# Expert rows of a decoder layer: blocks of 64 rows, two experts to a tile, and a loop stepped by two tiles

## The chip, the core and the metric

One NeuronCore of a Trainium2 chip runs one program: a decoder layer on 2 sequences of 1024 tokens, 256 features, float32. The metric is the device time of one execution in microseconds (us). The core's engines run at the same time and wait for one another through semaphores: TensorE (PE, with its weight loads shown as PEld), VectorE (DVE), ScalarE (ACT), GpSimd (POOL) and SyncE (SP, which here only issues DMAs). A letter q behind an engine's name (PEldq, ACTq, POOLq) marks work of that engine's sequencer, the part that reads instructions and hands them to the engine.

## What is computed

The layer is causal attention with 16 heads, cross attention to 77 context rows, and a mixture of experts (MoE). The change lies in the last, of which this is the reference (x is normalised first and the result is added to x):

```python
n_experts, expert_size, N_HEADS = 64, 128, 4
logits = xf @ expert_sel.T                       # xf: 2048 rows of 256
sel_val, sel_idx = jax.lax.top_k(jax.nn.sigmoid(logits), N_HEADS)
gates = jnp.zeros((N, n_experts)).at[jnp.arange(N)[:, None], sel_idx].set(sel_val)
h = jnp.einsum('nd,kde->nke', xf, keys)          # keys: 64 x 256 x 128
scores = jax.nn.relu(h) * gates[:, :, None]
out = jnp.einsum('nke,kev->nv', scores, values)  # values: 64 x 128 x 256
```

Each of the 2048 tokens goes to 4 of 64 experts: 8192 assigned rows.

## The kernel before

**Stages.** Self attention, cross attention in four chunks of tokens, routing, and the MoE loop, followed by a weighted sum and the output. Routing sorts the 8192 rows by expert into `xs`, a buffer in device memory: every expert's rows begin at a multiple of 128, and POOL scatters the rows there by indirect DMAs (line 515). During self attention SP has filled `xs` with blank rows. There are `MOE_TILES` = 8192/128 + 64 = 128 tiles of 128 rows, each of one expert, which is the most that can be needed; all 128 are always worked through, the unused ones with blank rows whose results are dropped. `owner` (DVE, lines 1698 and 1699) and one product on PE give the number of each tile's expert, which DVE writes as `etile` (line 1811).

**The loop over tiles**, one tile n at a time, with the engines a tile or two apart:

- SP loads tile n of `xs` into `xin`, a ring of 8 (line 446). It waits until PE has transposed the tile that was there.
- PE, `tile_T`: two 128x128 transposes into one of two PSUM banks (line 1004).
- ACT, `tile_in`: copies that bank to `xgT` (line 1315); `keys_of`: reads the number of the next tile's expert from `etile` into a register (`value_load`, line 1309) and copies that expert's keys into `ksel` (line 1310).
- PE, `tile_keys`: `ksel` is the stationary operand, `xgT` the moving one, so the hidden values come out transposed (line 1012).
- DVE, `hidden`: the positive part, into `hT` (line 1818).
- PE, `tile_values`: reads the expert's number into a register (line 1020), then multiplies `hT` with that expert's 256 columns of `vals`, which all lie in SBUF (line 1022).
- DVE, `result`: copies the rows to `ysb`, a ring of 8 (line 1840); `destinations`, once in four tiles: four small operations that work out where the rows go (lines 1826 to 1833).
- POOL: scatters the rows of `ysb` to `yg` by an indirect DMA (line 537).

A float32 product stands in the trace as two weight loads and two matmuls, a transpose as one of each. PE, DVE, POOL and SP have the loop written out tile by tile; ACT runs a hardware loop of eight tiles and writes the last eight out. Each engine takes its instructions in the written order, so these orders set what waits behind what. A `value_load` is three instructions of the sequencer: TENSOR_LOAD (the read), FUSED_REGOPS and SEQ_ASSERT (a range check). A matmul or copy whose address hangs on the register has one more FUSED_REGOPS ahead of it.

When all scatters have landed, SP reads `yg` back in 16 pieces (line 458), DVE adds them up with the gates (line 1854) and ACT's queue stores the output.

Of the kernel before, what the change touches and what calls it, by code (L numbers as in the profile page):

```python
# [27 lines left out]
P = 128  # L28
# [28 lines left out]
MOE_TILES = BATCH * SEQ * TOPK // P + EXPERTS  # L57
# [51 lines left out]
def build_program(nc, t):  # L109
    ctx = ExitStack()  # L110
    with ctx:
# [133 lines left out]
        iota_t = sb_in(m4, "iota_t", [EXPERTS, MOE_TILES])  # L245
        iota_ee = sb_in(m4, "iota_ee", [EXPERTS, P])
        iota_j = sb_in(m4, "iota_j", [P, GROUP, TOPK])
        owner = sb_in(m4, "owner", [EXPERTS, MOE_TILES])
# [7 lines left out]
        xgT = sb_in(m3, "xgT", [P, 2, KT * P])  # L256
        ksel = sb_in(m3, "ksel", [P, 4, KT * HID])
        hT = sb_in(m3, "hT", [P, 2, P])
        ysb = sb_in(m3, "ysb", [P, RING, DIM])
        etile = sb_in(m3, "etile", [P, MOE_TILES], I32)  # L260
# [37 lines left out]
        s_t3 = sem("s_t3"); s_xg = sem("s_xg")  # L298
        s_dst = sem("s_dst"); s_dj = sem("s_dj")
# [77 lines left out]
        def _(sp):  # L377
# [69 lines left out]

            for n in range(MOE_TILES):
                if n >= RING:
                    sp.wait_ge(s_t3, n - RING + 1)  # L450
                    sp.wait_ge(s_dst, (n - RING) // GROUP + 1)
                load_tile(n)

            sp.wait_ge(s_f2, MOE_TILES)
# [89 lines left out]
        def _(pe):  # L544
# [452 lines left out]
            pe.matmul(sc[:, 1, 0:MOE_TILES], iota_ee[:], owner[:], start=True, stop=True).then_inc(s_m, 1)  # L997
            pe.wait_ge(s_map, 1)

            def tile_T(n, s, use):  # L1000
                pe.wait_ge(s_ld[s % RING], use * 16 + 16)

                for k in range(KT):
                    last = pe.transpose(tb[s % 2][:, P * k:P * (k + 1)], xin[:, s % RING, P * k:P * (k + 1)], ident[:])  # L1004
                last.then_inc(s_t3, 1)

            def tile_keys(n, s):


                pe.wait_ge(s_xg, n + 1)  # L1010
                for k in range(KT):
                    last = pe.matmul(sc[:, s % 2, 0:P], ksel[:, s % 4, HID * k:HID * (k + 1)], xgT[:, s % 2, P * k:P * (k + 1)],  # L1012
                                     start=k == 0, stop=k == KT - 1)
                last.then_inc(s_f1, 1)

            def tile_values(n, s):

                if isinstance(n, int) and n == 0:
                    pe.wait_ge(s_vals, 16)
                e = pe.value_load(etile[0:1, bass.ds(n, 1)], min_val=0, max_val=EXPERTS - 1)  # L1020
                pe.wait_ge(s_h, n + 1)
                pe.matmul(sc[:, 2 + s % 2, 0:DIM], hT[:, s % 2, :], vals[:, bass.ds(e, 1), :].rearrange("p o d -> p (o d)"),  # L1022
                          start=True, stop=True).then_inc(s_f2, 1)

            for n in range(MOE_TILES + 2):
                if n < MOE_TILES:
                    tile_T(n, n, n // RING)
                if 1 <= n <= MOE_TILES:
                    tile_keys(n - 1, n - 1)
                if n >= 2:  # L1030
                    tile_values(n - 2, n - 2)

        @block.scalar
        def _(act):
# [271 lines left out]
            act.wait_ge(s_keys, 16)  # L1306
            def keys_of(n, s):

                e = act.value_load(etile[0:1, bass.ds(n, 1)], min_val=0, max_val=EXPERTS - 1)
                act.activation(ksel[:, s % 4, :], keys[:, bass.ds(e, 1), :].rearrange("p o d -> p (o d)"), ACT.Copy)  # L1310

            def tile_in(n, s):

                act.wait_ge(s_t3, n + 1)
                act.activation(xgT[:, s % 2, :], tb[s % 2][:, 0:KT * P], ACT.Copy).then_inc(s_xg, 1)  # L1315

            keys_of(0, 0)
            with act.Fori(0, MOE_TILES // 8 - 1) as it:
                for i in range(8):
                    tile_in(it * 8 + i, i)  # L1320
                    keys_of(it * 8 + (i + 1), i + 1)
            for n in range(MOE_TILES - 8, MOE_TILES):
                tile_in(n, n)
                if n + 1 < MOE_TILES:
                    keys_of(n + 1, n + 1)
# [6 lines left out]
        def _(dve):  # L1332
# [320 lines left out]
            def tiles_used(k):  # L1653
# [3 lines left out]
                then(dve.tensor_scalar(tiles_i[:, 0], counted, float(P - 1), None, ALU.add))  # L1657
                then(dve.tensor_scalar(tiles_i[:, 1], tiles_i[:, 0], P.bit_length() - 1, None, ALU.arith_shift_right))
# [151 lines left out]
            dve.tensor_copy(etile_f[:], sc[:, 1, 0:MOE_TILES])  # L1810
            do(dve.tensor_copy(etile[:], sc[:, 1, 0:MOE_TILES]))
# [3 lines left out]
            def hidden(n, s):  # L1815

                dve.wait_ge(s_f1, n + 1)
                dve.tensor_scalar(hT[:, s % 2, :], sc[:, s % 2, 0:P], 0.0, None, ALU.max).then_inc(s_h, 1)  # L1818
# [17 lines left out]
            def result(n, s):  # L1836
                dve.wait_ge(s_f2, n + 1)
                if n >= RING:
                    dve.wait_ge(s_ys[s % RING], 16 * (n // RING))
                dve.tensor_copy(ysb[:, s % RING, :], sc[:, 2 + s % 2, 0:DIM]).then_inc(s_y, 1)  # L1840

            for n in range(MOE_TILES + 1):
                if n < MOE_TILES:
                    if n % GROUP == 0:
                        destinations(n // GROUP)
                    hidden(n, n)
# [91 lines left out]
```

## Time and profile before

| What | Value |
|---|---|
| Time, median of 3 runs (range) | 1213.56 us (1212.7 to 1218.08) |
| The profiled execution | 1214.5 us, span of its instructions 1212.7 us |
| PE, DVE, ACT, POOL busy in the span | 1032.3, 704.0, 584.7, 533.7 us |
| The MoE loop in the profiled execution | from about 1003 us to 1175 us of the span |
| Sum and output behind it | 1175 to 1212.7 us |

The shares of the whole span are means over stages with different limits. The change is in the loop of 172 us (and in the constants of routing ahead of it), so the stretch from 1003 to 1175 us is the one to read. A line of the profile names the source line, the engine, the operation, and what is written and read (out<-in); a wait names what ended it, and "issue" there is time in which the engine waited for nothing that the profile shows, such as its sequencer still being at an earlier step.

### The profile page before, as it was taken

How to read it: one execution, taken by the hardware profiler on the slowest of the kernel's cores; microseconds unless marked ns; L12 is line 12 of the kernel's file. 1: busy time of each engine (PE TensorE's matmuls, PEld its weight loads, DVE VectorE, ACT ScalarE, POOL GpSimd, SP SyncE). 2: the span in 40 equal slices, each digit the busy share in tenths (PEclk: the TensorE clock that was granted, in tenths of full speed). 3: DMA queues.
4: the chain of work that ended last, by engine and by line, in shares of the span. 5: the costliest groups of instructions: out<-in, count | busy, mean ns of one | idle time of the engine just before them, and what ended most of it. 6: DMA issues, size and time to landing. Idle time of an engine off the chain costs nothing.

```text
span 1212.7 us, 20304 instructions
## 1 busy us (share of the span) xinstructions
PE 1032.3 (85%) x6080; PEld 639.7 (53%) x6080; DVE 704.0 (58%) x1581; ACT 584.7 (48%) x1337; POOL 533.7 (44%) x470
## 2 busy tenths in 40 slices
PE   7899999997899799999999889788988619998930
PEld 4455555553554356555555545434545408887830
DVE  7755575558351656655576424665567725666638
ACT  1555655554451356555565541455555305665620
POOL 3544664455160156544664200001023775777750
PEclk9899999999899899999999989888889758999975
DMA  6021202120120221221201130070011665655527
GB/s 216 23 63 50 59 28 66 45 66 23 45 63 5 70 67 28 61 66 44 66 22 54 54 114 27 0 315 0 1 36 37 273 219 170 183 172 181 138 88 272
DMA packets 80387, 106.46 MB, mean 88 GB/s; under 512 B 12780, under 2 KB 70970, under 8 KB 79681
## 3 DMA queue, kind: packets, MB, share of 16 engines
q1 hardware_dynamic: 68800, 86.44, 22.3%
q0 software_dynamic: 9216, 17.08, 4.0%
q10 hardware_dynamic: 2304, 2.10, 0.5%
q8 instruction: 36, 0.59, 0.2%
q14 instruction: 31, 0.25, 0.1%
HBM read 84.19 MB, written 46.01 MB: 107 GB/s over the span
## 4 chain that ended last, share of the span: by engine, by line
PE 62%; DVE 15%; issue 7%; ACT 6%; DMA 4%; POOL 4%; SPq 1%; DVEq 0%; POOLq 0%; ACTq 0%
PE scores L588 12%; PE bank L626 10%; PE bank L611 8%; PE bank L556 5%; PE bank L550 4%; PE scores L760 4%; DVE nmax L1382 3%; DMA yg<-ysb,dest 3%; PE scores L1022 3%; DVE x L1854 2%; POOL xs L515 2%; PE scores L1012 2%; PE scores L592 2%; PE bank L821 2%; PE bank L840 2%
## 5 line engine op out<-in xcount | busy, mean ns | idle before, releaser
L476 POOL TENSOR_TENSOR qk<-t 32x512 f32<-32x512 f32 x248 | 314.4, 1268 | 330.9 <-DVE t L1376 288.1
L1055 ACT ACTIVATE pt<-bank 128x512 f32<-128x512 f32 (+3 forms) x320 | 148.2, 505 | 202.3 <-PE bank L611 201.9
L1382 DVE TENSOR_REDUCE nmax<-scores 128x1 f32<-128x128 f32 (+7 forms) x256 | 183.3, 753 | 99.3 <-PE scores L592 98.4
L1047 ACT ACTIVATE probs<-scores,nmax 128x128 f32<-128x128 f32 (+7 forms) x256 | 188.0, 742 | 77.6 <-DVE nmax L1382 75.3
L588 PE MATMUL scores<-qk 64*128 64x512 f32 (+3 forms) x768 | 164.2, 533 | 24.1 <-ACT probs L1047 13.6
L611 PE MATMUL bank<-ident,probs 128*128 128x128 f32 x1152 | 169.0, 279 | 16.6 <-DVE pt L1389 9.8
L611 PEld LDWEIGHTS bank<-ident,probs 128*128 128x128 f32 x1152 | 130.4, 143 | 59.6 <-issue 30.4
L537 POOL DMA_INDIRECT yg<-ysb,dest x128 | 126.1, 985 | 48.5 <-issue 27.1
L626 PE MATMUL bank<-pt,v 128*64 128x512 f32 (+3 forms) x768 | 132.8, 495 | 0.2 <-ACT pt L1055 0.2
L550 PE MATMUL bank<-xT,wbuf 128*128 128x512 f32 x256 | 120.2, 593 | 1.4 <-DVE xT L1491 1.4
L588 PEld LDWEIGHTS scores<-qk 64*128 64x128 f32 x768 | 64.9, 190 | 78.0 <-issue 47.6
L626 PEld LDWEIGHTS bank<-pt,v 128*64 128x64 f32 x768 | 52.7, 138 | 76.4 <-issue 67.9
L1022 PE MATMUL scores<-vals,hT 128*128 x256 | 80.7, 397 | 9.3 <-DVE hT L1818 8.6
L515 POOL DMA_INDIRECT xs<-x,slots x64 | 62.3, 973 | 50.0 <-DVE slots L1677 31.6
L1310 ACT ACTIVATE ksel<-keys 128x256 f32 x128 | 53.3, 417 | 55.7 <-issue 54.9
L1012 PE MATMUL scores<-xgT,ksel 128*128 128x128 f32 x512 | 79.5, 279 | 0.0
L1840 DVE COPY ysb<-scores 128x256 f32<-128x256 f32 x128 | 54.1, 423 | 38.6 <-DMA yg<-ysb,dest 21.6
L1401 DVE TENSOR_TENSOR oT<-bank,inv_b 128x512 f32 (+1 forms) x32 | 22.0, 686 | 92.2 <-PE bank L626 92.2
L1374 DVE TENSOR_TENSOR t<-bank,cos_t 128x512 f32<-128x512 f32 x64 | 44.1, 689 | 48.1 <-PE bank L550 45.7
L821 PE MATMUL bank<-ident,sx 128*77 128x128 f32 x256 | 45.6, 306 | 29.5 <-ACT ptx L1179 27.7
L1004 PE MATMUL bank<-ident,x 128*128 128x128 f32 x256 | 49.9, 278 | 22.8 <-DMA x<-xs 22.8
L1012 PEld LDWEIGHTS scores<-xgT,ksel 128*128 128x128 f32 x512 | 68.6, 195 | 0.3 <-ACT xgT L1315 0.2
(242 smaller groups left out, 1395.1 us busy)
## 6 DMA issues: line engine op xcount, KB each, us to landing
xs<-in_blank SPq DMA_DIRECT2D x16, 1056.0 KB, 6.4
x<-xs SPq DMA_DIRECT2D x128, 132.0 KB, 2.2
inv_b<-inv SPq DMA_DIRECT2D x64, 128.0 KB, 3.0
vals<-yg SPq DMA_DIRECT2D x16, 512.0 KB, 10.8
wbuf<-in_wqkv SPq DMA_DIRECT2D x16, 384.0 KB, 3.5
xb<-in_x SPq DMA_DIRECT2D x2, 1024.0 KB, 7.4
inv<-rsT SPq DMA_DIRECT2D x128, 1.0 KB
x<-xb SPq DMA_DIRECT2D x2, 1024.0 KB, 4.4
```

What stands on the lines that cost most here:

```text
L476: pool.tensor_tensor(qk[at:at + 32, u, PARTS[j] // 2, cols], t1[rows, j % 2], t2[rows, j % 2], ALU.add).then_inc(s_rot, 1)
L515: pool.indirect_dma_start(t["xs"], bass.IndirectOffsetOnAxis(ap=slots[:, c:c + 1], axis=0), x3[:, CHUNK * (k % XBUF) + i, :], None).then_i ...
L537: pool.indirect_dma_start(t["yg"], bass.IndirectOffsetOnAxis(ap=dest[:, s:s + 1], axis=0), ysb[:, s % RING, :], None, bounds_check=ASSIGNE ...
L550: last = pe.matmul(bank, wbuf[:, u, k, which * P:(which + 1) * P], xT[:, seq, k, HALF * half:HALF * (half + 1)], start=k == 0, stop=k == K ...
L588: last = pe.matmul(sc[:, score_bank(k, hh, c), 0:w], qk[rows, u, 0, k * P:(k + 1) * P], qk[rows, u, 1, c:c + w], start=True, stop=not diag)
L611: last = pe.transpose(tb[idx % 2][:, P * i:P * (i + 1)], probs[:, (2 * k + hh) % PROBS, (c + i) * P:(c + i + 1) * P], ident[:])
L626: last = pe.matmul(ob[DH * hh:DH * (hh + 1), q0:HALF], v[:, u, kt, DH * hh:DH * (hh + 1)], (pt if g else pt0)[:, hh, kt, q0:HALF], start=k ...
L1012: last = pe.matmul(sc[:, s % 2, 0:P], ksel[:, s % 4, HID * k:HID * (k + 1)], xgT[:, s % 2, P * k:P * (k + 1)], start=k == 0, stop=k == KT - 1)
L1022: pe.matmul(sc[:, 2 + s % 2, 0:DIM], hT[:, s % 2, :], vals[:, bass.ds(e, 1), :].rearrange("p o d -> p (o d)"), start=True, stop=True).then ...
L1047: act.activation(probs[:, n % PROBS, 0:(k + 1) * P], scores_of(k, hh), ACT.Exp, bias=nmax[:, n:n + 1], accum_out=rs[:, n:n + 1]).then_inc( ...
L1055: act.activation(turned(k, hh, c, n), turned_bank(idx, n), ACT.Copy).then_inc(s_ev["act"], 1)
L1382: dve.tensor_reduce(nmax[:, n:n + 1], scores_of(k, hh), axis=AX, op=ALU.max, negate=True).then_inc(s_mx, 1)
```

## The change

Experts' rows now begin at multiples of `BLOCK` = 64, so there are at most 8192/64 + 64 = 192 blocks, that is 96 tiles of 128 rows, each of two blocks whose experts can differ. `etile` has one number for each block; the destinations use it by halves of the partitions. The blank fill, the tables and `owner` follow in size.

All engines step by a duo of tiles (`DUO` = 2, 48 duos). In a duo:

- PE transposes both tiles into one whole PSUM bank, and ACT copies it to `xgT` at once (128x512).
- The first product is turned round: the stationary operands are now 64 columns of `xgT`, the moving ones the keys. The first block of a tile takes its keys straight from `keys` (address in a register), the second from a copy in `ksel` that ACT makes. The two write different halves of the partitions.
- The hidden values come out with rows on partitions, so DVE's positive part goes to `hid`, PE transposes it once for each tile (`hidden_T`) and DVE copies that to `hT` (`hidden_turned`).
- The second product: the first block's values straight from `vals`, the second's from `vsel`, which ACT copies too (`vals_of`).
- PE reads a tile's first expert number ahead of the keys and again ahead of the values, ACT a tile's second one ahead of each copy.
- ACT's hardware loop has 12 duos in its body, runs three times, and 12 duos are written out behind it. ACT also waits for the values in SBUF before it begins.

```diff
-MOE_TILES = BATCH * SEQ * TOPK // P + EXPERTS
+BLOCK = P // 2
+MOE_BLOCKS = BATCH * SEQ * TOPK // BLOCK + EXPERTS
+MOE_TILES = MOE_BLOCKS * BLOCK // P
+DUO = 2
+DUOS = MOE_TILES // DUO
...
             for n in range(MOE_TILES):
                 if n >= RING:
-                    sp.wait_ge(s_t3, n - RING + 1)
+                    sp.wait_ge(s_t3, (n - RING) // DUO + 1)
                     sp.wait_ge(s_dst, (n - RING) // GROUP + 1)
                 load_tile(n)
...
+            def first_expert(n):
+                return pe.value_load(etile[0:1, bass.ds(2 * n, 1)], min_val=0, max_val=EXPERTS - 1)
+
+            def with_keys(g):
+                if g == 0:
+                    pe.wait_ge(s_keys, 16)
+                e = [first_expert(DUO * g + i) for i in range(DUO)]
+                pe.wait_ge(s_xg, g + 1)
+                for i in range(DUO):
+                    cols = slice(HID * i, HID * (i + 1))
+                    for k in range(KT):
+                        pe.matmul(sc[0:BLOCK, g % 2, cols], xgT[:, g % 2, i, P * k:P * k + BLOCK],
+                                  keys[:, bass.ds(e[i], 1), HID * k:HID * (k + 1)].rearrange("p o d -> p (o d)"), start=k == 0, stop=k == KT - 1)
+                        last = pe.matmul(sc[BLOCK:P, g % 2, cols], xgT[:, g % 2, i, P * k + BLOCK:P * (k + 1)],
+                                         ksel[:, (DUO * g + i) % (3 * DUO), HID * k:HID * (k + 1)], start=k == 0, stop=k == KT - 1)
                 last.then_inc(s_f1, 1)
...
+            def with_values(g):
...
+                e = [first_expert(DUO * g + i) for i in range(DUO)]
+                pe.wait_ge(s_vs, DUO * (g + 1))
+                pe.wait_ge(s_ht, g + 1)
+                for i in range(DUO):
+                    cols = slice(DIM * i, DIM * (i + 1))
+                    pe.matmul(sc[0:BLOCK, 2 + g % 2, cols], hT[:, g % 2, i, 0:BLOCK], vals[:, bass.ds(e[i], 1), :].rearrange("p o d -> p (o d)"),
+                              start=True, stop=True)
+                    last = pe.matmul(sc[BLOCK:P, 2 + g % 2, cols], hT[:, g % 2, i, BLOCK:P], vsel[:, (DUO * g + i) % (4 * DUO), :], start=True, stop=True)
+                last.then_inc(s_f2, 1)
+
+            for g in range(DUOS + 3):
+                if g < DUOS:
+                    rows_in_T(g)
+                if 1 <= g <= DUOS:
+                    with_keys(g - 1)
+                if 2 <= g <= DUOS + 1:
+                    hidden_T(g - 2)
+                if g >= 3:
+                    with_values(g - 3)
...
+            def rows_in(g, s):
+                act.wait_ge(s_t3, g + 1)
+                act.activation(xgT[:, s % 2].rearrange("p i n -> p (i n)"), tb[s % 2][:], ACT.Copy).then_inc(s_xg, 1)
+
+            for i in range(DUO):
+                keys_of(i, i)
+            with act.Fori(0, DUOS // 12 - 1) as it:
+                for j in range(12):
+                    rows_in(it * 12 + j, j)
+                    for i in range(DUO):
+                        keys_of(it * (12 * DUO) + (DUO * (j + 1) + i), DUO * (j + 1) + i)
+                    for i in range(DUO):
+                        vals_of(it * (12 * DUO) + (DUO * j + i), DUO * j + i)
...
+            def result(g):
+                dve.wait_ge(s_f2, g + 1)
+                r = DUO * g % RING
+                if DUO * g >= RING:
+                    for s in range(r, r + DUO):
+                        dve.wait_ge(s_ys[s], 16 * (DUO * g // RING))
+                dve.tensor_copy(ysb[:, r:r + DUO, :].rearrange("p i d -> p (i d)"), sc[:, 2 + g % 2, :]).then_inc(s_y, DUO)
+
+            for g in range(DUOS + 2):
+                if g < DUOS:
+                    if g % (GROUP // DUO) == 0:
+                        destinations(g // (GROUP // DUO))
+                    hidden(g)
+                if 1 <= g <= DUOS:
+                    hidden_turned(g - 1)
+                if g >= 2:
+                    result(g - 2)
```

How the instructions stand on an engine: MATMUL, ACTIVATE and the like are the engine's work, TENSOR_LOAD and ISA are steps of its sequencer, `sc` is named scores and the PSUM banks bank4 to bank7. One tile on PE before (the three tiles' numbers n, n-1 and n-2 interleave, and the piece repeats):

```order
L1004 MATMUL bank5<-ident,x3 128x128 x2
L1012 MATMUL scores<-xgT,ksel 128x128 x2
L1020 TENSOR_LOAD etile
L1020 ISA x2
L1022 ISA
L1022 MATMUL scores<-vals,hT 128x256
```

There is one register read in it, behind six transposes and products of which none hangs on it.

On PE in the changed kernel, the first half of a duo's piece, from the last transposes of the rows to the first products with the keys (of eight):

```order
L1013 MATMUL bank5<-ident,x3 128x128 [waits s_ld3]
L1013 MATMUL bank5<-ident,x3 128x128
L1018 TENSOR_LOAD etile
L1018 ISA x2
L1018 TENSOR_LOAD etile
L1018 ISA x2
L1030 ISA [waits s_xg]
L1030 MATMUL scores<-keys,xgT 64x128
L1032 MATMUL scores<-ksel,xgT 64x128
```

The products with the keys had no register read ahead of them; now two stand there in a row, and of the eight products each pair has an address step (L1030 ISA) of its own.

On PE, the second half of the piece, from the transposes of the hidden values to the products with the values:

```order
L1040 MATMUL bank6<-ident,hid 128x128 [waits s_h]
L1040 MATMUL bank6<-ident,hid 128x128
L1018 TENSOR_LOAD etile
L1018 ISA x2
L1018 TENSOR_LOAD etile
L1018 ISA x2
L1052 ISA [waits s_ht,s_vs]
L1052 MATMUL scores<-vals,hT 64x256
L1054 MATMUL scores<-vsel,hT 64x256
L1052 ISA
```

Two more reads stand between the transposes of the hidden values and the values' products, which have two address steps and wait for two semaphores.

ACT before, one tile in its hardware loop:

```order
L1315 ACTIVATE xgT<-bank4 128x256 [waits s_t3]
L1309 ISA
L1309 TENSOR_LOAD etile
L1309 ISA x2
L1310 ISA
L1310 ACTIVATE ksel<-keys 128x256
L1314 REGISTER_ALU
```

ACT in the changed kernel, the beginning of one duo (two copies of keys; the two of values behind them read alike):

```order
L1357 ACTIVATE xgT<-bank4 128x512 [waits s_t3]
L1344 ISA
L1344 TENSOR_LOAD etile
L1344 ISA x2
L1348 ISA
L1348 ACTIVATE ksel<-keys 128x256
L1344 ISA
L1344 TENSOR_LOAD etile
L1344 ISA x2
L1348 ISA
L1348 ACTIVATE ksel<-keys 128x256
```

One copy of rows now has four register reads with a copy each behind it, where one had one.

## Rows read from the trace of the kernel before

**Rows 1.** Busy time of each engine by stretches; the loop's middle is the first.

```profile
core 0: us, PE busy (x) PEld busy (x) DVE busy (x) ACT busy (x) POOL busy (x), PEclk, DMA share, GB/s
1020.00:1140.00 120.00, 112.33 (x779) 99.31 (x778) 78.35 (x295) 73.91 (x196) 91.67 (x94) 1.00 0.60 176
940.00:970.00 30.00, 18.48 (x152) 13.86 (x150) 23.35 (x85) 9.84 (x21) 23.00 (x24) 0.79 0.69 276
1003.00:1008.00 5.00, 4.89 (x19) 4.06 (x20) 1.64 (x7) 2.29 (x6) 0.00 (x0) 0.50 0.83 235
```

**Rows 2.** Timeline, POOL in the loop: start us, us, engine line, [idle before <-releaser].

```profile
1060.82 0.99 POOL L537 DMA_INDIRECT yg<-ysb,dest  x1 [0.30 <-issue]
1062.11 0.99 POOL L537 DMA_INDIRECT yg<-ysb,dest  x1 [0.30 <-issue]
```

**Rows 3.** The loop's end: the chain of work that ended last, start us, us, what.

```profile
1173.02 2.11 DMA yg<-ysb,dest
1175.13 0.02 issue
```

**Rows 4.** Timeline, PE, one tile in the loop and the beginning of the next.

```profile
1060.82 0.38 PE L1004 MATMUL bank<-ident,x 128*128 128x128 f32 x2
1061.04 0.61 PE L1012 MATMUL scores<-xgT,ksel 128*128 128x128 f32 x4
1061.48 0.60 PE L1022 MATMUL scores<-vals,hT 128*128 x2
1061.92 0.38 PE L1004 MATMUL bank<-ident,x 128*128 128x128 f32 x2
```

**Rows 5.** Steps of PE's sequencer, line 1020: duration min/median/max ns, first and last start.

```profile
L1020 PEldq TENSOR_LOAD <-etile x128: 295/302/685, 1005.3 to 1162.4; - x128
L1020 PEldq FUSED_REGOPS  x128: 151/151/165, 1005.8 to 1162.7; - x128
L1020 PEldq SEQ_ASSERT  x128: 18/18/28, 1006.1 to 1163.0; - x128
```

**Rows 6.** The same of lines 1022 and 819, and the last values' weights in the timeline.

```profile
L1022 PEldq FUSED_REGOPS  x128: 46/46/51, 1006.1 to 1163.0; - x128
L819 PEldq EVENT_SEMAPHORE  x63: 51/51/51, 776.4 to 941.7; - x63
1163.13 0.30 PEld L1022 LDWEIGHTS scores<-vals,hT 128*128 128x128 f32 x2 [0.47 <-issue]
```

**Rows 7.** Timeline, ACT: in its hardware loop, then in the tiles written out.

```profile
1060.14 0.38 ACT L1315 ACTIVATE xgT<-bank 128x256 f32<-128x256 f32 x1 [1.38 <-PE bank L1004]
1060.85 0.42 ACT L1310 ACTIVATE ksel<-keys 128x256 f32 x1 [0.33 <-issue]
1061.24 0.38 ACT L1315 ACTIVATE xgT<-bank 128x256 f32<-128x256 f32 x1
...
1160.09 0.38 ACT L1315 ACTIVATE xgT<-bank 128x256 f32<-128x256 f32 x1
1160.71 0.42 ACT L1310 ACTIVATE ksel<-keys 128x256 f32 x1 [0.24 <-issue]
```

**Rows 8.** Waits in the loop, 1004 to 1164 us: total us, times, longest.

```profile
ACT ksel L1310 <- issue: 42.8, 121, 0.7
PEld scores L1022 <- issue: 13.5, 22, 1.7
```

**Rows 9.** Attention's products with 64 stationary columns (line 626), 72.5 to 75.8 us, and a sequencer's step.

```profile
L626 PE MATMUL bank<-pt,v x22: 272/486/592, 72.2 to 75.5; 128*64 128x512 f32 x10, 128*64 128x384 f32 x4, 128*64 128x256 f32 x4, 128*64 128x128 f32 x4
L582 PEldq ALU_OP  x1: 32/32/32, 72.6 to 72.6; - x1
```

**Rows 10.** Timeline, PE: from 64 stationary columns to another shape.

```profile
74.66 1.14 PE L626 MATMUL bank<-pt,v 128*64 128x384 f32 x10
75.73 0.92 PE L588 MATMUL scores<-qk 64*128 64x384 f32 x4
```

**Rows 11.** DVE's costs: groups of the page, and a 512 column operation.

```profile
L1840 DVE COPY ysb<-scores 128x256 f32<-128x256 f32 x128 | 54.1, 423 | 38.6 <-DMA yg<-ysb,dest 21.6
L1374 DVE TENSOR_TENSOR t<-bank,cos_t 128x512 f32<-128x512 f32 x64 | 44.1, 689 | 48.1 <-PE bank L550 45.7
L1831 DVE TENSOR_REDUCE which<-mine 128x4 f32<-128x16 f32 x32 | 5.4, 170 | 1.1
```

**Rows 12.** Timeline before the loop: the expert numbers and the first loads.

```profile
980.54 0.28 DVE L1811 CAST etile<-scores 128x128 int32<-128x128 f32 x1
1000.93 3.65 SPq L446 DMA_DIRECT2D x<-xs  x8
1003.11 1.30 PE L1004 MATMUL bank<-ident,x 128*128 128x128 f32 x4 [22.81 <-DMA x<-xs]
```

**Rows 13.** DMA issues, 940 to 1003 us: the load of the values.

```profile
vals<-in_vals SPq DMA_DIRECT2D x1, 23.7
954.50 0.33 SPq L380 DMA_DIRECT2D vals<-in_vals  x1
```

More of the change, by code:

```diff
@@ L298, in build_program @@
         s_t3 = sem("s_t3"); s_xg = sem("s_xg")
+        s_th = sem("s_th"); s_ht = sem("s_ht"); s_vs = sem("s_vs")
         s_dst = sem("s_dst"); s_dj = sem("s_dj")
@@ L996, in _ @@
             pe.wait_ge(s_own, 1)
-            pe.matmul(sc[:, 1, 0:MOE_TILES], iota_ee[:], owner[:], start=True, stop=True).then_inc(s_m, 1)
+            pe.matmul(sc[:, 1, 0:MOE_BLOCKS], iota_ee[:], owner[:], start=True, stop=True).then_inc(s_m, 1)
             pe.wait_ge(s_map, 1)
[L1000 to L1004, printed above, removed]
-                last.then_inc(s_t3, 1)
@@ L1025, in _, with rows_in_T @@
[L1025 to L1031, printed above, removed]
+            def rows_in_T(g):
+                for i in range(DUO):
+                    n = DUO * g + i
+                    pe.wait_ge(s_ld[n % RING], n // RING * 16 + 16)
+                    for k in range(KT):
+                        last = pe.transpose(tb[g % 2][:, KT * P * i + P * k:KT * P * i + P * (k + 1)], xin[:, n % RING, P * k:P * (k + 1)], ident[:])
+                last.then_inc(s_t3, 1)
@@ L1306, in _, with second_of, vals_of @@
             act.wait_ge(s_keys, 16)
+            act.wait_ge(s_vals, 16)
+            def second_of(n):
+                return act.value_load(etile[0:1, bass.ds(2 * n + 1, 1)], min_val=0, max_val=EXPERTS - 1)
             def keys_of(n, s):
[L1309 to L1325, printed above, removed]
+                act.activation(ksel[:, s % (3 * DUO), :], keys[:, bass.ds(second_of(n), 1), :].rearrange("p o d -> p (o d)"), ACT.Copy)
+            def vals_of(n, s):
+                act.activation(vsel[:, s % (4 * DUO), :], vals[:, bass.ds(second_of(n), 1), :].rearrange("p o d -> p (o d)"), ACT.Copy).then_inc(s_vs, 1)
+            def rows_in(g, s):
[6 more added lines that the diff above has]
+                    rows_in(it * 12 + j, j)
+                    for i in range(DUO):
+                        keys_of(it * (12 * DUO) + (DUO * (j + 1) + i), DUO * (j + 1) + i)
+                    for i in range(DUO):
+                        vals_of(it * (12 * DUO) + (DUO * j + i), DUO * j + i)
+            for g in range(DUOS - 12, DUOS):
+                rows_in(g, g)
+                for i in range(DUO):
+                    if g + 1 < DUOS:
+                        keys_of(DUO * (g + 1) + i, DUO * (g + 1) + i)
+                for i in range(DUO):
+                    vals_of(DUO * g + i, DUO * g + i)
             for i in range(TILES_IN):
@@ L1834, in destinations @@
                                   ALU.add).then_inc(s_dst, 1)
[L1836 to L1846, printed above, removed]
-                if n >= 1:
-                    result(n - 1, n - 1)
+            def result(g):
[14 more added lines that the diff above has]
+                    result(g - 2)
             for i in range(TILES_IN):
```

56 lines of the change are left out of this document (29 added, 27 removed).

## The prediction

> **What bounds the kernel now.** I read the stretches of busy time first, then the timelines of single engines in the loop, then the waits, then the sequencers' own steps. In the loop's middle [rows 1] PE is busy 112 of 120 us, but POOL sets the pace: one indirect DMA of 0.99 us and 0.30 us of issue, start to start 1.29 us [rows 2]. 128 of them are 165 us of the 172.0 us from the first transpose at 1003.1 [rows 12] to the landing of the last scatter at 1175.1 [rows 3]; PE ends 11 us ahead, and the last nine scatters run on without it. PE is close behind: a tile takes it 1.10 us, 0.22 for two transposes, 0.44 for the first product and 0.44 for the second [rows 4]. So the loop has two bounds lying 0.2 us apart, and a change that takes POOL's work away is worth only what the next engine allows. What to see in the rows of the sequencers [rows 5, 6] is time that no share of busy time counts: in it PE's sequencer hands nothing on. Now it is hidden, since six transposes and products stand in the queue ahead of each read.
>
> **POOL.** 96 scatters instead of 128: 96 x 1.29 = 124 us, 41 us less. That is the gain if nothing takes POOL's place, and 2.58 us for a duo is the mark that every other engine has to stay under.
>
> **PE's own work for a duo.** Four transposes of rows 4 x 0.11 = 0.44. Keys: eight products, each as two matmuls of 128 columns. Two products that write different halves run side by side: on line 626, 22 matmuls of 512 to 128 columns began within 3.3 us [rows 9], where one after another at 0.11 us for 128 columns they would need 6.9. So keys cost 8 x 0.11 = 0.88, the values (256 columns) 4 x 0.22 = 0.88, the hidden transposes 2 x 0.11 = 0.22. Going from 64 stationary columns to another shape costs about 0.1: there the next matmul begins 0.07 us before the last one's shown end [rows 10], in the loop 0.16 us before [rows 4]. Four changes a duo are 0.4. Sum 2.8 us, 1.4 a tile where it was 1.1. The Trainium skill (TensorEngine Tiling (Array Packing), Key Properties) says that changing the tiling mode drains TensorE, and gives no price. Rows 10 agree with it; without a drain the sum would be 2.4, under POOL's mark, with it 2.8, over it.
>
> **PE's sequencer for a duo.** This is the term that I take to decide. A register read is TENSOR_LOAD 0.302, FUSED_REGOPS 0.151 and SEQ_ASSERT 0.018 [rows 5], then the address step 0.046 [rows 6]: 0.517 busy. The last read began at 1162.4 [rows 5] and its weights at 1163.13 [rows 6], 0.73 later, so the four gaps between the steps are some 0.055 each. One read that stands behind another thus costs 0.471 + 3 x 0.055 = 0.64. Its lower bound is 0.60 (start of the read to start of the assert, 1162.4 to 1163.0), its upper bound the 0.71 that ACT takes from one copy's start to the next over such a read in its hardware loop [rows 7]. Reads are longer at times, up to 0.685 [rows 5]; ACT's mean wait of 42.8/121 = 0.35 before ksel [rows 8], against 0.33 in the plain rows [rows 7], is 0.02 of that, and I take 0.05 for PE: 0.69. Before, a tile had one read and one address step, about 0.8 us, under PE's 1.10. A duo has four reads (2.76), six address steps, each with its gaps about 0.12 (0.72), and a second semaphore ahead of the values: such a step is 0.051 [rows 6] with a gap, 0.11. Sum **3.6 us a duo**, 1.8 a tile, where PE works 2.8 and POOL 2.58. The ends: 0.60 a read and 0.10 a step give 3.1; 0.80 a read and 0.15 a step give 4.2. I take 3.6, since 0.69 rests on PE's own rows. PE's queue can't hide this: it holds finished steps, and here the steps themselves are late. What is queued behind a read is everything on PE: keys, hidden transposes, values, then the next rows' transposes; ACT, DVE and POOL wait for those.
>
> **ACT for a duo.** From a copy's start over a read to the next 0.71 in the loop with address arithmetic and 0.62 to 0.64 without it [rows 7]; a duo has two of each, then 0.39 to the next rows' copy, and 0.02 for each longer read: 3.2 us in the 36 duos of the loop, 3.0 in the 12 behind it. It is over POOL's mark too, and under PE's 3.6, so it waits for t3.
>
> **What costs nothing.** DVE: two copies of 256 columns at 0.42, one of 512 at about 0.69, and half of four small operations at 0.17 and their gaps: 2.0 us a duo [rows 11], hidden under 3.6 and still under POOL's 2.58. SP: a load takes 0.46 to issue (eight in 3.65, [rows 12]) and two of them are due in 3.6. The longer `owner`, its product and the third copy of the expert numbers end at 980.5 [rows 12] plus about a microsecond, and the first tile is there at 1003; ACT's new wait for the values ends at 954.5 + 23.7 = 978.2 [rows 13]. That cover of 22 us is the scattering of rows by POOL, which stays as it is. The smaller blank fill lies in attention, where nobody waits for it; I put it at zero, within 1 us either way.
>
> **The sum.** The loop begins with two tiles for ACT and two more for the next transposes; the fourth load lands 3 x 0.46 = 1.4 us behind the first: start 1004.5. 48 x 3.59 = 172.3, to 1176.8. Behind the last address step: two products 0.45, a semaphore 0.06, the copy of 512 columns 0.69, 0.3 of issue, the second scatter 1.29 later, and 2.11 until it lands [rows 3]: 4.9. At the start PE runs at the granted clock 0.50 (1.2 GHz) [rows 1], where its 2.8 are up to 5.6, for about one duo: 1.0 net. Landing at 1182.7 instead of 1175.1, **7.6 us later**; the sum and output behind it stay. So the profiled execution's own 1214.5 becomes 1222; that execution lies 0.9 over the median of 1213.56, and I expect a median of 1221. POOL's 41 us are given back to PE's sequencer.
>
> **Rivals.**
> - ACT is the bound: PE's steps cost their lower bound (3.1), and ACT's 3.2 decides. 36 x 3.2 + 12 x 3.0 = 151 us of ACT from 1004; the last rows' copy begins at about 1152.7, PE then has two rounds of reads and products left (some 6 us) and the tail 4.9: 1163.6, 11.5 us earlier, 1203. For it: 0.60 is within a tenth of the rows. Against: it needs all steps at the low end.
> - The reads are hidden: PE bound by its 2.8 of work, 1004.5 + 134 + 4.9 = 1143.8, 31 us earlier, 1183. It needs reads that overlap each other; rows 5 show the steps one after another.
> - Slower by longer reads: PE and ACT now read eight times in 3.6 us, where they read twice in 1.29, beside POOL's DMA instructions. If a read averages 0.45 (rows 5 have some up to 0.685), a duo is 0.6 longer: 29 us more, 1250. It decides from a mean of about 0.40.
> - A short queue: the sequencer gets few instructions ahead of PE, so that most of two reads lies bare twice a duo: about 4.5, 1265. Against: the step of line 582, which stands behind all those products of line 626, ran at 72.6, and PE began the last of them at 75.5 [rows 9].
> - Every read at its slow end, 0.685: 4 x 0.38 x 48 = 73 us more, 1295. The rows' median of 0.302 over 128 reads speaks against it. The Trainium skill (DMA: Bandwidth & Descriptors, Latency and other measured facts) gives `tensor_load` a floor of about 600 ns. By that, an estimate, a duo would be 1.2 us longer and the time 1280; the trace disagrees with 295 to 302 ns.
> - The clock falls: PE busy 2.8 of 3.6 us. From 940 to 970 it was busy 18.5 of 30 us and the granted clock averaged 0.79 [rows 1], a mix of both levels. At 1.2 GHz throughout a duo is 5.6, 1319. In the loop the share of busy time is higher than there.
>
> **How the numbers follow.** Sequencer-bound as worked out 0.60 (1208 to 1236 on its own), ACT 0.13, hidden reads 0.05, longer reads 0.10, a short queue 0.06, slow end 0.03, clock 0.03. Of the 0.60, 0.38 is slower by over 0.5% (6 us, about what a measurement of this kernel can tell from no change), 0.19 within it and 0.03 faster, since 0.1 us a duo is 5 us; of ACT's 0.13, 0.09 is faster. Faster 0.03 + 0.09 + 0.05 = 0.17, same 0.19 + 0.04 = 0.23, slower 0.38 + 0.22 = 0.60. The range runs from 1200 to 1256: it leaves out the hidden reads, the short queue, the slow end, the clock and a little of ACT, 0.2 in all.
>
> **What the profile will show.** If I am right: PE's duo 3.6 us start to start; gaps on PE ahead of the keys and ahead of the values that end by "issue"; POOL idle about 1 us a duo, waiting for DVE's ysb, with no wait for landed scatters; ACT waiting for the transposes by some 0.3 us a duo; two scatters behind PE's end instead of nine. Pairs of keys' matmuls should begin 0.11 us apart. Wrong if ACT never waits (ACT's rival), if POOL is back to back (steps hidden), if reads average over 0.40, or if the granted clock in the loop is under 1.

## The result, and the profile after

The changed kernel takes 1230.1 us (median of 9 runs, 1221.55 to 1231.37), the kernel before 1212.7 us (median of 9, 1211.38 to 1218.08). The ratio is 1.012, 95% interval 1.01 to 1.0141: slower by 1.2%. It is taken over all runs; the two medians alone are 17.4 us, 1.4%, apart. The forecast was 1221, in a range of 1200 to 1256. The profiled execution took 1231.28 us, with a span of 1229.5; it is compared with the 1214.5 of the profiled execution before.

First the busy time in the loop's middle (columns as in [rows 1]):

```profile
core 0: us, PE busy (x) PEld busy (x) DVE busy (x) ACT busy (x) POOL busy (x), PEclk, DMA share, GB/s
1020.00:1140.00 120.00, 101.37 (x988) 64.81 (x984) 58.03 (x165) 74.00 (x164) 63.98 (x65) 1.00 0.45 137
```

In [rows 1] PE was busy 112 of 120 us and POOL 92. Now it is 101 and 64, at the same full clock (1.00, 2.4 GHz): every engine has room, and the loop is longer. What was taken from POOL is there (65 scatters where 94 stood), but POOL now stands still between duos. The timeline of POOL, against [rows 2]:

```profile
1081.02 0.98 POOL L544 DMA_INDIRECT yg<-ysb,dest  x1 [1.29 <-DVE ysb L1898]
1082.31 0.98 POOL L544 DMA_INDIRECT yg<-ysb,dest  x1 [0.30 <-issue]
1084.63 0.98 POOL L544 DMA_INDIRECT yg<-ysb,dest  x1 [1.33 <-DVE ysb L1898]
1085.92 0.98 POOL L544 DMA_INDIRECT yg<-ysb,dest  x1 [0.30 <-issue]
```

The second scatter of a duo still follows 1.29 us after the first, but the next duo's first one waits 1.3 us for the rows in `ysb`, of which 0.3 is the issue that [rows 2] had too. The waits of 1004 to 1185 us (total us, times, longest) lead on from there:

```profile
POOL yg L544 <- DVE ysb L1898: 78.8, 46, 17.9
DVE ysb L1898 <- PE scores L1054: 57.0, 46, 1.5
...
PEld scores L1052 <- issue: 36.1, 48, 1.0
ACT xgT L1357 <- PE bank L1013: 35.7, 36, 19.9
...
PE scores L1052 <- DVE hT L1874: 21.6, 40, 0.8
```

POOL waits for DVE, DVE for PE, ACT for PE, and PE's weights wait for "issue". The last line names DVE's copy of `hT`; the timeline of PE and the steps of its sequencer show what it really was. One duo on PE, against [rows 4] (eight pairs of products with the keys; the first of each pair stands here, for the first two pairs and the last):

```profile
1079.97 0.32 PE L1030 MATMUL scores<-keys,xgT 128*64 x1
...
1080.13 0.27 PE L1030 MATMUL scores<-keys,xgT 128*64 x1
...
1080.79 0.27 PE L1030 MATMUL scores<-keys,xgT 128*64 x1
...
1081.00 0.44 PE L1040 MATMUL bank<-ident,hid 128*128 128x128 f32 x2
1081.92 0.42 PE L1052 MATMUL scores<-vals,hT 128*64 x1 [0.49 <-DVE hT L1874]
...
1082.94 0.66 PE L1013 MATMUL bank<-ident,x 128*128 128x128 f32 x4
1083.77 0.32 PE L1030 MATMUL scores<-keys,xgT 128*64 x1 [0.17 <-issue]
```

And the sequencer's steps, as in [rows 5, 6], with the starts of the first and the last: the two reads ahead of the values, the two address steps of the values, and the two reads ahead of the keys.

```profile
L1018 PEldq TENSOR_LOAD <-etile x2: 300/332/365, 1080.4 to 1081.1; - x2
L1018 PEldq SEQ_ASSERT  x2: 18/18/18, 1081.0 to 1081.6; - x2
...
L1052 PEldq FUSED_REGOPS  x2: 51/51/51, 1081.8 to 1081.9; - x2
...
L1018 PEldq TENSOR_LOAD <-etile x2: 304/382/459, 1082.2 to 1082.9; - x2
...
L1030 PEldq FUSED_REGOPS  x4: 46/48/51, 1083.7 to 1084.1; - x4
```

The products with the values begin at 1081.92, right behind their first address step (1081.8), which stands behind two reads (1080.4, 1081.1). The products with the keys begin at 1083.77, right behind theirs (1083.7), which stands behind the next two reads (1082.2, 1082.9). The `hT` that these values use was copied a duo earlier, so the wait named in the timeline had long been over: it is the sequencer that is late. From one duo's keys to the next it is 3.80 us here (two of the four reads are longer ones, 0.37 and 0.46 us), and the sequencer has hardly a gap in them.

### The profile page after: what moved, and what is told of

Read it like the earlier page. It is cut to its first block, busy times and chain, and to the rows that moved or that the text cites. A ratio compares the mean times of both kernels' runs of the same rounds, so it can differ in the third digit from the quotient of the medians.

```text
span 1229.5 us, 21303 instructions
## 1 busy us (share of the span) xinstructions
PE 1033.3 (84%) x6496; PEld 604.9 (49%) x6496; DVE 686.1 (56%) x1438; ACT 594.8 (48%) x1321; POOL 501.8 (41%) x438
## 4 chain that ended last, share of the span: by engine, by line
PE 66%; DVE 17%; issue 6%; ACT 5%; POOL 3%; DMA 1%; SPq 1%; DVEq 0%; POOLq 0%; ACTq 0%
PE scores L595 12%; PE bank L633 10%; PE bank L618 8%; PE bank L563 4%; PE bank L557 4%; PE scores L767 4%; PE scores L1052 4%; PE scores L1030 3%; DVE nmax L1431 3%; DVE x L1914 2%; POOL xs L522 2%; PE scores L599 2%; PE bank L828 2%; PE bank L1013 2%; PE bank L847 2%
## 5 line engine op out<-in xcount | busy, mean ns | idle before, releaser
L544 POOL DMA_INDIRECT yg<-ysb,dest x96 | 94.5, 984 | 95.5 <-DVE ysb L1898 78.8
L1052 PE MATMUL scores<-vals,hT 128*64 x192 | 51.5, 391 | 24.7 <-DVE hT L1874 21.6
L1898 DVE COPY ysb<-scores 128x512 f32<-128x512 f32 x48 | 33.2, 692 | 58.7 <-PE scores L1054 58.0
L563 PE MATMUL bank<-wbuf,xT 128*128 128x128 f32 x512 | 63.8, 279 | 0.7 <-ACT xT L1097 0.7
L563 PEld LDWEIGHTS bank<-wbuf,xT 128*128 128x128 f32 x512 | 61.0, 196 | 1.5 <-ACT xT L1097 0.9
L557 PEld LDWEIGHTS bank<-xT,wbuf 128*128 128x128 f32 x256 | 44.4, 193 | 32.9 <-issue 32.9
L1503 DVE TENSOR_REDUCE mx<-scores 128x8 f32<-128x616 f32 x32 | 25.4, 792 | 60.1 <-PE scores L817 60.1
```

The source lines that it names most:

```text
L544: pool.indirect_dma_start(t["yg"], bass.IndirectOffsetOnAxis(ap=dest[:, s:s + 1], axis=0), ysb[:, s % RING, :], None, bounds_check=ASSIGNE ...
L557: last = pe.matmul(bank, wbuf[:, u, k, which * P:(which + 1) * P], xT[:, seq, k, HALF * half:HALF * (half + 1)], start=k == 0, stop=k == K ...
L563: last = pe.matmul(bank[:, P * i:P * (i + 1)], xT[:, seq, k, P * tt:P * (tt + 1)], wbuf[:, u, k, 2 * P:3 * P], start=k == 0, stop=k == KT - 1)
L1052: pe.matmul(sc[0:BLOCK, 2 + g % 2, cols], hT[:, g % 2, i, 0:BLOCK], vals[:, bass.ds(e[i], 1), :].rearrange("p o d -> p (o d)"), start=True ...
```

## The experiments

A measure that serves for all kernels is the duo as PE's sequencer has it: the start of the last register read of the loop less that of the first, divided by the duos between them (47.75 with four reads a duo, 47.8 with five, 47.5 with two). It includes the slow first duos and the short last ones, so it can lie a few hundredths beside the pace in the middle. For the changed kernel the row is

```profile
L1018 PEldq TENSOR_LOAD <-etile x192: 298/303/642, 1007.0 to 1183.5; - x192
```

and so 176.5/47.75 = 3.70 us. The ratio is against the kernel before on the same chip, with its 95% interval. The kernel before took between 1212.7 and 1215.0 us (medians) on these chips, so a difference between two rows of the table can hold some 2 us of that.

| Kernel | Median us (runs) | Ratio | Duo us |
|---|---|---|---|
| changed kernel | 1230.1 (9) | 1.012 (1.01 to 1.0141) | 3.70 |
| e1_pe_reads_once | 1199.4 (4) | 0.9869 (0.9828 to 0.991) | 2.98 |
| e2_act_reads_once | 1228.86 (5) | 1.0105 (1.007 to 1.0139) | 3.70 |
| e3_both_read_once | 1198.09 (4) | 0.9867 (0.9824 to 0.991) | 2.96 |
| e6_one_read_more | 1256.78 (4) | 1.0341 (1.0299 to 1.0383) | 4.29 |
| e4_turn_earlier | 1231.3 (4) | 1.0149 (1.0125 to 1.0174) | 3.73 |
| e7_value_reads_first | 1226.44 (4) | 1.0115 (1.0089 to 1.0141) | 3.67 |
| e8_fixed_key_addresses | 1209.94 (10) | 0.9982 (0.9959 to 1.0005) | 3.31 |
| e5_read_once_turn_earlier | 1204.27 (4) | 0.9929 (0.9905 to 0.9952) | 3.13 |
| e9_reads_before_wait | 1185.57 (4) | 0.9758 (0.9734 to 0.9783) | 2.69 |

**PE reads each number once** (two reads a duo instead of four; the read in `with_keys` is kept in `held`, and `with_values` takes it from there):

```diff
+            held = [None] * 3
...
-                e = [first_expert(DUO * g + i) for i in range(DUO)]
+                e = held[g % 3] = [first_expert(DUO * g + i) for i in range(DUO)]
...
-                e = [first_expert(DUO * g + i) for i in range(DUO)]
+                e = held[g % 3]
```

> PE keeps the two expert numbers that it read ahead of the keys in registers and uses them again for the values, so a duo has two reads on PE instead of four; nothing else differs from the changed kernel (1230 us, 3.65 us a duo). Theory (the steps of PE's sequencer set the duo): they fall to about 2 x 0.69 + 0.72 + 0.11 = 2.2 us, ACT's chain of four reads and copies becomes the bound at 3.2 to 3.3 us, the loop is 48 x 0.4 = 17 to 21 us shorter, 1209 to 1213 us. In the profile ACT no longer waits for transposes. Rival (PE's own matmuls with 64 columns and the changes of shape are the bound): the duo stays at 3.6 to 3.7, 1228 to 1232 us. Rival (ACT is the bound already): unchanged too, but with ACT never waiting for PE.

Measured 1199.4: not 17 to 21 but 31 us less than the changed kernel, and faster than the kernel before. The duo fell from 3.70 to 2.98 us (96 reads from 1002.3 to 1143.8). That PE's reads carry the loss is shown; that ACT would stop the gain at 3.2 us a duo is not. ACT's timeline in this kernel:

```profile
1087.93 0.58 ACT L1359 ACTIVATE xgT<-bank 128x512 f32<-128x512 f32 x1
1088.44 0.42 ACT L1350 ACTIVATE ksel<-keys 128x256 f32 x1
1089.35 0.42 ACT L1350 ACTIVATE ksel<-keys 128x256 f32 x1 [0.49 <-issue]
1089.98 0.42 ACT L1354 ACTIVATE vsel<-vals 128x256 f32 x1 [0.22 <-issue]
1090.63 0.42 ACT L1354 ACTIVATE vsel<-vals 128x256 f32 x1 [0.23 <-issue]
1090.95 0.58 ACT L1359 ACTIVATE xgT<-bank 128x512 f32<-128x512 f32 x1
```

Here ACT never waits for a bank, so this is its own chain: 3.02 us from 1087.93 to 1090.95. The first of the four reads hides under the longer copy of the rows (0.51 to the next copy's start, where I had priced 0.71), and the rows' copy starts 0.32 behind the last one.

**ACT reads each number once** (the copy of the values takes the register of the copy of the keys):

```diff
-            def vals_of(n, s):
+            def vals_of(n, s, e=None):
...
+                e = second_of(n) if e is None else e
...
-                        vals_of(it * (12 * DUO) + (DUO * j + i), DUO * j + i)
+                        vals_of(it * (12 * DUO) + (DUO * j + i), DUO * j + i, read[i])
```

> ACT keeps the number that it read for the keys' copy and uses it again for the copy of the values in the next duo (read anew once in twelve duos), so a duo has two reads on ACT instead of four; PE is as in the changed kernel. Theory (PE's sequencer is the bound): the duo stays at 3.6 to 3.7 us, within 3 us of the changed kernel's 1230, and ACT waits about 0.9 us a duo for transposes instead of 0.3. Rival (ACT is the bound): ACT's chain falls from 3.2 by 2 x 0.25 to 0.3 and the time by 48 x 0.55 = 26 us, 1204 us.

Measured 1228.86, as without it: ACT's reads lie beside PE's longer chain. ACT only waits longer for PE's transposes, 34.3 us where it was 10.3 between 1012 and 1140 us.

**Both.** The edits of the two runs above together.

> Both edits of the two runs above at once. Theory: neither the sequencer of PE (2.2 us a duo) nor ACT (2.7) is left as the bound; PE's own 2.8 us of work with four changes of shape is, close over POOL's 2.58: 48 x 0.85 = 41 us less than the changed kernel, 1186 to 1194 us, which is under the kernel before (1213). Granted clock 1.0 through the loop. Rival (column tiling costs more than the 0.1 us a change that I priced, or the clock falls): over 1200 us.

Measured 1198.09, above the expected 1186 to 1194 and no different from PE's edit alone. So something else holds the duo at 3.0. The busy time of the loop's middle tells what:

```profile
1020.00:1140.00 120.00, 120.00 (x1204) 78.63 (x1204) 71.05 (x202) 82.35 (x202) 78.94 (x81) 1.00 0.52 156
```

PE is busy 120.00 of 120 us. With the reads gone its own work is the bound, and this is 2.99 us, where I had added up 2.8. One duo of it in PE's timeline:

```profile
1086.95 0.66 PE L1013 MATMUL bank<-ident,x 128*128 128x128 f32 x4
1087.54 0.32 PE L1032 MATMUL scores<-keys,xgT 128*64 x1
...
1087.69 0.27 PE L1032 MATMUL scores<-keys,xgT 128*64 x1
...
1088.35 0.27 PE L1032 MATMUL scores<-keys,xgT 128*64 x1
...
1088.56 0.44 PE L1042 MATMUL bank<-ident,hid 128*128 128x128 f32 x2
1088.93 0.43 PE L1054 MATMUL scores<-vals,hT 128*64 x1
...
1089.20 0.38 PE L1054 MATMUL scores<-vals,hT 128*64 x1
...
1089.63 0.38 PE L1054 MATMUL scores<-vals,hT 128*64 x1
```

Pairs of keys' products follow each other by 0.11 and those of the values by 0.21 (0.11 and 0.22 were predicted). A change from 128 to 64 stationary columns costs some 0.2: from the first transpose to the first keys 0.59 instead of 0.44, and 0.15 instead of 0.11 to the second. A change back costs 0.1: from the last keys to the transposes 0.21 instead of 0.11. Two of each are 0.6, where I had 0.4.

**One read more** on PE, whose result nobody uses, ahead of the keys:

```diff
                 e = [first_expert(DUO * g + i) for i in range(DUO)]
+                first_expert(DUO * g)
```

> One read more for each duo on PE, ahead of the keys, whose number is not used; the rest is the changed kernel. Theory (PE's sequencer is the bound): every duo is longer by one chain, 0.64 to 0.69 us, 48 x 0.66 = 32 us, 1258 to 1264 us. Rival (PE's matmuls or ACT are the bound and the reads lie beside them): 0 to 5 us more.

Measured 1256.78, 27 us more than the changed kernel, just under the expected 1258 to 1264. The duo grew from 3.70 to 4.29 (240 reads from 1003.2 to 1208.5): by this measure, which holds the ends of the loop, one read costs 0.59 us of the duo. DVE's copies to `ysb`, one a duo, give it for the middle (1020 to 1140 us), in the changed kernel and in this one:

```profile
L1898 DVE COPY ysb<-scores x33: 691/692/693, 1020.9 to 1138.6; 128x512 f32<-128x512 f32 x33
...
L1899 DVE COPY ysb<-scores x28: 690/692/693, 1022.4 to 1139.0; 128x512 f32<-128x512 f32 x28
```

They come 117.7/32 = 3.68 and 116.6/27 = 4.32 us apart, 0.64 more, the 0.64 that the prediction had for a read without the share of the longer ones. Nothing hides it.

**Hidden transposes ahead of the keys**, with all reads kept: the shape changes twice in a duo instead of four times.

```diff
+                if 2 <= g <= DUOS + 1:
+                    hidden_T(g - 2)
                 if 1 <= g <= DUOS:
                     with_keys(g - 1)
-                if 2 <= g <= DUOS + 1:
-                    hidden_T(g - 2)
```

> The changed kernel with one move on TensorE: the two transposes of the hidden values stand directly behind the rows' transposes, ahead of the keys, so that a duo changes twice instead of four times between 128 and 64 stationary columns. Theory (the sequencer's steps set the duo): the work falls from 3.0 to some 2.7 us a duo, the steps stay at 3.62, so the time stays: 1226 to 1233. Rival (TensorE's work sets it): 48 times 0.3 less, 1212 to 1218.

Measured 1231.3, unchanged. PE's work is then less (95.21 us busy of the 120 where it was 101.37), and the time stays: the work of the engine does not set it. Nor did a wait eat up a gain: from the values' last address step to the next read, with the wait for the hidden values now in between, the sequencer needs 0.17 us on average in this trace and 0.16 in the changed kernel's (1020 to 1140 us).

**The values' reads far ahead of their use.** Four reads as before, two of them moved ahead of the rows' transposes:

```diff
             for g in range(DUOS + 3):
+                early = [first_expert(DUO * (g - 3) + i) for i in range(DUO)] if g >= 3 else None
...
-                    with_values(g - 3)
+                    with_values(g - 3, early)
```

> The changed kernel with the same four reads in a duo, but the two for the values moved ahead of the rows' transposes, far from the products that use them. Theory (the sum of the sequencer's steps counts, wherever they stand): 1226 to 1233. Rival (a read costs only because its product stands right behind it and waits for it): two of the four reads are hidden, 0.6 to 1.3 us a duo less, at most down to the 3.0 of TensorE's work: 1200 to 1204.

Measured 1226.44, in the theory's range and far from the rival's 1200 to 1204. Among these two places it is not the place of a read that costs, but the sum of the steps.

**Fixed addresses for the first blocks' keys**, all four reads kept:

```diff
-                                  keys[:, bass.ds(e[i], 1), HID * k:HID * (k + 1)].rearrange("p o d -> p (o d)"), start=k == 0, stop=k == KT - 1)
+                                  keys[:, i:i + 1, HID * k:HID * (k + 1)].rearrange("p o d -> p (o d)"), start=k == 0, stop=k == KT - 1)
```

> The changed kernel with all four reads kept, but the first blocks' products take the keys of expert 0 or 1, whose address is fixed: this leaves out the choice of the expert for half of the first product, so that it is not what the layer computes. It takes four address steps out of each duo. Theory: at 0.12 each a duo is 0.48 shorter, 3.14, a little more where ScalarE's chain of about 3.1 to 3.2 shows: 48 times 0.4 to 0.48 = 19 to 23 less, 1206 to 1212. Rival (address steps cost nothing, only reads do): 1226 to 1233.

Measured 1209.94, 20 us less, within the expected 1206 to 1212. The duo is 3.31 (192 reads from 1002.2 to 1160.4), 0.39 less for four address steps: 0.10 each at least. (In the changed kernel's rows above, the four of the keys begin 0.13 apart, from 1083.7 to 1084.1.) ACT now waits for PE only 2.9 us in 13 places between 1012 and 1140 us, so it is near to being the bound itself and may hide a part of the four steps' price. I did not separate the two.

**Reads once, and the hidden transposes ahead of the keys.** The edits of e3 and e4 together.

> TensorE and ScalarE read each expert number once, and the hidden transposes stand ahead of the keys. Theory: with the reads gone TensorE's own work of 3.0 us a duo sets the pace, and two changes of shape fewer take 0.3 of it: 48 times 0.3 = 14 less than with the reads alone taken away (1198), so 1181 to 1187; POOL's 2.58 a duo is next. Rival (a wait outside TensorE holds the duo at 3.0): unchanged at 1195 to 1201.

Measured 1204.27: neither the expected gain of 14 us nor no change, but 6 us lost against the reads alone. PE was busy only 106.53 of the 120 us. The work had fallen, and a gap had come. The timeline of all engines around it, and the sequencer's reads between 1088 and 1090 us:

```profile
1087.92 0.43 DVE L1875 TENSOR_SCALAR hid<-scores 128x256 f32<-128x256 f32 x1 [0.72 <-PE scores L1034]
...
1089.16 0.38 PE L1042 MATMUL bank<-ident,hid 128*128 128x128 f32 x2
...
1089.99 0.32 PE L1032 MATMUL scores<-keys,xgT 128*64 x1 [0.45 <-ACT xgT L1362]
```

```profile
L1020 PEldq TENSOR_LOAD <-etile x2: 302/397/492, 1088.4 to 1089.0; - x2
```

DVE ended the hidden values at 1088.35, and the first read began at 1088.4; in each of the 39 duos whose hidden values ended between 1020 and 1140 us it began 0.05 us behind that end. The transposes that wait for those values now stand ahead of the reads, and the sequencer takes its instructions in order: while it stood at that wait it couldn't run the reads ahead. They began when the wait ended and were over only at 1089.9, and PE lacked its keys' products for 0.45 us. The second of the two reads was a long one, 0.492; over the whole stretch PE lacked 13.5 us in some 39 duos, 0.35 each. (The wait is put down to ACT's copy of rows; that copy, over at 1089.96, is the next duo's, which these products don't need.)

**Reads ahead of that wait.** One more move, to put this reading to the test; `with_keys` then takes the registers from `held`:

```diff
+                if 1 <= g <= DUOS:
+                    held[(g - 1) % 3] = [first_expert(DUO * (g - 1) + i) for i in range(DUO)]
                 if 2 <= g <= DUOS + 1:
                     hidden_T(g - 2)
                 if 1 <= g <= DUOS:
                     with_keys(g - 1)
```

> The kernel with reads once and the hidden transposes ahead of the keys, with one more move: TensorE's two reads stand ahead of the hidden transposes instead of behind them. Theory: in the run before, the sequencer stood at the wait for the hidden values and had both reads, 1.3 us, still behind it (first read at 1088.40, right after DVE's copy ended at 1088.35), which left TensorE 0.3 to 0.45 us bare in each duo; ahead of that wait they lie under the values' products, and the duo falls from 3.09 to TensorE's work of 2.7: 48 times 0.39 = 19 less than 1204, so 1183 to 1189. Rival (the two changes of shape cost something else in this order): unchanged at 1201 to 1207.

Measured 1185.57, as expected: 19 us less than the run before, 2.4% under the kernel before. It is the fastest of all. From the values' semaphore step (L1051) to the first read it was 1.19 us on average in the run before (1020 to 1140 us) and is 0.48 here, as in the run without the move (e3, 0.49): the reads no longer stand behind the wait. The duo is 2.69 us:

```profile
L1020 PEldq TENSOR_LOAD <-etile x96: 298/304/486, 1004.0 to 1131.8; - x96
```

Its busy time in the loop's middle (to 1130 us, since this loop ends earlier) and POOL's timeline:

```profile
1020.00:1130.00 110.00, 110.00 (x1228) 81.42 (x1227) 70.80 (x203) 82.61 (x205) 80.39 (x82) 1.00 0.59 174
```

```profile
1087.21 0.98 POOL L544 DMA_INDIRECT yg<-ysb,dest  x1 [0.30 <-issue]
1088.50 0.99 POOL L544 DMA_INDIRECT yg<-ysb,dest  x1 [0.30 <-issue]
1089.79 0.98 POOL L544 DMA_INDIRECT yg<-ysb,dest  x1 [0.30 <-issue]
1091.16 0.98 POOL L544 DMA_INDIRECT yg<-ysb,dest  x1 [0.39 <-issue]
```

PE is full, and POOL is nearly back to back again, two scatters in 2.58 of 2.69 us. Here the change gives 29 us (against 1214.44 for the kernel before on this chip) of the 41 that fewer scatters could give: the loop has its two bounds close together once more, as in [rows 1, 2], on 96 tiles instead of 128.

## Why the prediction came out as it did

**The mechanism was right.** The forecast said that PE's sequencer takes POOL's place, and the runs show it from both sides: two reads fewer give 31 us, one more costs 27, while less work on PE (e4), fewer reads on ACT (e2) and reads in another place (e7) change nothing that the intervals can tell. The signs named in advance are there: gaps on PE ahead of keys and values, POOL idle 1 us a duo, ACT waiting 0.3 us a duo for transposes (10.3 us between 1012 and 1140), pairs of keys 0.11 apart, full clock from 1020 us on, no `ysb` copy waiting for a landed scatter. One came out otherwise: four scatters behind PE's end, not two (the tail, below).

**The rivals.** Longer reads: the median of 192 is 303 ns, against 302 in [rows 5], and their mean in the trace is 0.325 us, against 0.336 before and the 0.40 from which this rival decides. So they are no longer than before; the time of 1230 comes from elsewhere. The Trainium skill (DMA: Bandwidth & Descriptors, Latency and other measured facts) gives `tensor_load` a floor of about 600 ns; the trace disagrees, with 303. ACT as the bound: refuted for this kernel by e2, but it stands close behind at 3.0. A short queue and a lower clock don't show in the loop's middle.

**Why 1230 and not 1221.** The last scatter landed at 1192.15 instead of the predicted 1182.7, some 9.5 us later, in three terms:

- The start, 2.5 us: PE's first read was at 1007.0, not at 1004.5. Of this 0.9 is the fourth tile, whose transposes began 2.3 us behind the first tile's (1007.02 and 1004.74) and not 1.4. The other 1.6 is the first tile itself: [rows 12] have its transposes at 1003.11, here they are at 1004.74. That part can't be laid to the loop. The kernels of the experiments, which differ from this one only inside the loop, have their first transposes anywhere from 999.7 to 1004.8.
- The loop, 4.1 us: from the first read to the last address step of the values (1184.4) it is 177.4 us, where 48 x 3.59 = 172.3 and 1.0 for the clock at the start had been set. Some 1.2 of it is the loop's beginning: the seventh read came at 1014.7, 7.7 us behind the first, where the later pace gives 5.5, so that 2.2 and not 1.0 were lost. The granted clock was 0.50 from 1008 to 1012 us and 1.00 from 1016 to 1020, later than in the kernel before (0.94 on average from 1008 to 1013); how much of the 2.2 is the clock and how much the filling of the loop, no run separates. The rest is the pace, 3.65 us a duo from there to the last read instead of 3.59. The steps between 1020 and 1140 us, each counted from its start to the start of the next, tell which term was mis-sized: the four reads take 2.74 (2.76 had been set), the second semaphore 0.10 (0.11), the six address steps 0.84 (0.72). So a read was priced rightly at 0.69, and an address step takes 0.14 instead of 0.12. The same count in e6 gives 0.68 a read; one read more cost 0.64 there, since the other steps took a little less.
- The tail, 2.9 us: from the last address step to the landing 7.8 us instead of 4.9. This is the step of the sum that failed outright. The rows of the end:

```profile
1184.35 0.42 PE L1052 MATMUL scores<-vals,hT 128*64 x1 [0.58 <-issue]
...
1184.87 0.98 POOL L544 DMA_INDIRECT yg<-ysb,dest  x1 [0.30 <-DVE ysb L1898]
1185.04 0.38 PE L1052 MATMUL scores<-vals,hT 128*64 x1
...
1185.53 0.69 DVE L1898 COPY ysb<-scores 128x512 f32<-128x512 f32 x1 [0.97 <-PE scores L1054]
1186.15 0.98 POOL L544 DMA_INDIRECT yg<-ysb,dest  x1 [0.30 <-issue]
1187.44 0.98 POOL L544 DMA_INDIRECT yg<-ysb,dest  x1 [0.30 <-issue]
1188.73 0.98 POOL L544 DMA_INDIRECT yg<-ysb,dest  x1 [0.30 <-issue]
1190.03 0.98 POOL L544 DMA_INDIRECT yg<-ysb,dest  x1 [0.30 <-issue]
```

PE ended the last duo but one at 1183.76 and the last at 1185.42: with no transposes of rows and no keys left, the last duos come 1.7 us apart, not 3.6, and POOL at 2.58 a duo is the bound again for these few. Four scatters began behind PE's end, not two (in the kernel before it is eight behind 1163.8, not nine as the prediction counts); the last one, at 1190.03, needed 2.1 to land, as in [rows 3].

**What was mis-sized without showing.** PE's work was put at 2.8 us and is 2.99, since a change to 64 stationary columns costs 0.2 and not 0.1; ACT's chain was put at 3.2 and is about 3.0. Both lie under 3.6, so the forecast didn't feel them, but the rivals did: "hidden reads" at 1183 could not have come from this order of work. With both reads halved it ended at 1198 (e3); 1185.57 took a different order of PE's instructions as well. The Trainium skill (TensorEngine Tiling (Array Packing), Key Properties) says that changing the tiling mode drains TensorE. The trace agrees in that each change costs time: some 0.3 us for a change to 64 columns and back (e3's timeline), and e9's duo of 2.69 against 2.99, with one such pair less, gives the same 0.30.

## What to carry to other kernels

When a change takes work from the bounding engine, add up the sequencer's steps (register reads, range checks, address steps) of each other engine per turn of the loop, since no share of busy time counts them: here four reads were 2.7 us of a duo of 3.7, and leaving out two of them turned a loss of 17 us into a gain of 16 (e1, against 1215.0 for the kernel before on its chip). A register that has been read can be used again; and where a read must stay, put it ahead of the waits in its engine's order, since it can't run ahead of a wait that stands before it. At the end of a loop, ask which engine is behind when the others have run out of work.

## What the runs showed that I had not expected

- A better order of work can cost time through the sequencer: the same move of the hidden transposes lost 6 us with the reads behind their wait (e5, 3.13 us a duo) and gained 13 with the reads ahead of it (e9, 2.69), against 2.96 without the move (e3).
- The price of a change of stationary columns is not symmetric: 0.2 us from 128 to 64 columns, of which 0.04 to 0.06 shows only between the first product and the second, and 0.1 back.
- The wait that a timeline names can be one that ended long before: "DVE hT" on PE (21.6 us in 40 places) in the changed kernel, and "ACT xgT" in e5, were both the sequencer's own lateness. In e1, where PE reads half as often, the wait for `hT` is gone from the list.
